# Feed-forwards with token roots in two parts and the last group rescaled by tile, and softmax attention's inner groups written out on VectorE and ScalarE

## What was changed

In a feed-forward the aggregates and roots are made for the first 8 tiles, then the aggregates of 24 tiles before the first scales and of 32 before the first rounding; the other roots follow the second group's scales. ScalarE waits for them before group 2. The last group's rescale is done by tile, and PE's transposes wait for one more tile each. In the feed-forward ahead of the attention the last batch of raw statistics has 18 tiles in place of 28; the attention's own start makes the rest. In the attention, the loop over groups 1 to 14 is written out on VectorE and ScalarE, and both take z of the next group after the projection of the same unit, not before it. GpSimd, PE and the DMA queue keep their loops.

```diff
+    def aggregate(self, v, first, count):
+        for r in range(first, first + count):
+            ins = v.bn_aggr(self.mv[:, r, :], self.stats[:, r, :])
+        return ins
+
+    def roots(self, v, chain, first, count):
+        span = slice(first, first + count)
+        chain.link(v.tensor_scalar(self.var[:, span], self.mv[:, span, 1], self.eps, None, ALU.add))
+        rsqrt(v, chain, self.rstd[:, span], self.var[:, span], self.tmp[:, span])
...
-RAW_BESIDE_END = (8, 12, 28)
+RAW_BESIDE_END = (8, 12, 18)
+FIRST_TILES, TILES_BESIDE_SCALES = 2 * GT, 24
...
             chain.link(v.memset(ln.tmp[:], 0.0))
-            ln.statistics(v, chain, None, first_part=1)
-            v.scalar_tensor_tensor(shift[:], ln.mv[:, :, 0], -1.0, ln.rstd[:], ALU.mult, ALU.mult).then_inc(stats_ready, 1)
+            chain.link(ln.aggregate(v, 0, FIRST_TILES))
+            ln.roots(v, chain, 0, FIRST_TILES)
+            shifts(0, FIRST_TILES)
+            ln.aggregate(v, FIRST_TILES, TILES_BESIDE_SCALES)
             z_scales(0)
+            rest = FIRST_TILES + TILES_BESIDE_SCALES
+            chain.link(ln.aggregate(v, rest, TILES - rest))
             z_round(0)
             z_scales(1)
+            ln.roots(v, chain, FIRST_TILES, TILES - FIRST_TILES)
+            shifts(FIRST_TILES, TILES - FIRST_TILES)
...
+            def h_rescale_by_tile(i):
+                for r in range(GT):
+                    pool.wait_ge(h_rounded, i * GT + (r + 1))
+                    pool.wait_ge(h_turned, (i - 1) * GT + (r + 1))
+                    quant_h.rescale(pool, hq[:, 0:GT * INNER], r, GT).then_inc(hq_ready, 1)
             groups_in_order(pool, body)
-            h_rescale(GROUPS - 1)
+            h_rescale_by_tile(GROUPS - 1)
...
+                if isinstance(i, int) and i * GT == FIRST_TILES:
+                    act.wait_ge(stats_ready, 2)
...
             def h_turn(i, r):
+                if r == 0 or not there(i, 1):
+                    pe.wait_ge(hq_ready, i + (min(r + 2, GT) if not there(i, 1) else 1))
                 if r == 0:
-                    pe.wait_ge(hq_ready, i + 1)
...
@@ attention, VectorE
                 for k in range(GROUP_UNITS):
                     g, j = quad_of(k), k % UNITS
-                    if k == Z_UNIT + 1 and ahead:
-                        keep_low_z(i + 1)
                     if k + 3 < GROUP_UNITS or ahead:
                         biased_max(*unit_behind(i, k, 3))
                     if has_slot(g, j // 2, ahead):
                         (keep_low_second if j % 2 else keep_low_first)(*projection(i, g, j // 2))
+                    if k == Z_UNIT + 1 and ahead:
+                        keep_low_z(i + 1)
...
-            loop_groups(v, 1, GROUPS - 1, lambda i: body(i, False, True))
+            for i in range(1, GROUPS - 1):
+                body(i, False, True)
@@ attention, ScalarE
-                    if k == Z_UNIT + 1 and ahead:
-                        take_high_z(z_use(i))
                     if has_slot(g, j // 2, ahead):
                         (take_high_second if j % 2 else take_high_first)(*projection(i, g, j // 2))
+                    if k == Z_UNIT + 1 and ahead:
+                        take_high_z(z_use(i))
...
-            loop_groups(act, 1, GROUPS - 1, lambda i: body(i, False, True))
+            for i in range(1, GROUPS - 1):
+                body(i, False, True)
```

More of the change, by code:

```diff
@@ L1253, in round_back, with rescale @@
         return v.scalar_tensor_tensor(steps, sized, ROUND, steps, ALU.max, ALU.subtract, reverse1=True)
-    def rescale(self, eng, out):
-        return eng.tensor_tensor(self.blocked(out), self.blocked(self.steps[:]), self.per_block(self.scale[:], self.blocks), ALU.mult)
+    def rescale(self, eng, out, part=0, parts=1):
+        at, size, blocks = self.width // parts * part, self.width // parts, self.blocks // parts
+        scale = self.scale[:, part * blocks:(part + 1) * blocks]
+        return eng.tensor_tensor(self.blocked(out[:, at:at + size]), self.blocked(self.steps[:, at:at + size]), self.per_block(scale, blocks), ALU.mult)
 class Fp4Weights:
@@ L1438, in _, with shifts @@
                 ln.raw(v, 0, TILES, x_res)
+            def shifts(first, count):
+                span = slice(first, first + count)
+                v.scalar_tensor_tensor(shift[:, span], ln.mv[:, span, 0], -1.0, ln.rstd[:, span], ALU.mult, ALU.mult).then_inc(stats_ready, 1)
             chain.link(v.memset(ln.tmp[:], 0.0))
-            ln.statistics(v, chain, None, first_part=1)
-            v.scalar_tensor_tensor(shift[:], ln.mv[:, :, 0], -1.0, ln.rstd[:], ALU.mult, ALU.mult).then_inc(stats_ready, 1)
+            chain.link(ln.aggregate(v, 0, FIRST_TILES))
+            ln.roots(v, chain, 0, FIRST_TILES)
+            shifts(0, FIRST_TILES)
+            ln.aggregate(v, FIRST_TILES, TILES_BESIDE_SCALES)
             z_scales(0)
+            rest = FIRST_TILES + TILES_BESIDE_SCALES
+            chain.link(ln.aggregate(v, rest, TILES - rest))
             z_round(0)
             z_scales(1)
+            ln.roots(v, chain, FIRST_TILES, TILES - FIRST_TILES)
+            shifts(FIRST_TILES, TILES - FIRST_TILES)
             def raw_for_attention(n):
@@ L2208, in body @@
                     g, j = quad_of(k), k % UNITS
+                    if has_slot(g, j // 2, ahead):
+                        (take_high_second if j % 2 else take_high_first)(*projection(i, g, j // 2))
                     if k == Z_UNIT + 1 and ahead:
                         take_high_z(z_use(i))
-                    if has_slot(g, j // 2, ahead):
-                        (take_high_second if j % 2 else take_high_first)(*projection(i, g, j // 2))
                     if k + 2 < GROUP_UNITS or ahead:
```

## What the kernel has to compute

```python
def fp4_quant_dequant(x):                     # along the last dim, blocks of 16
    xb = x.reshape(shape[:-1] + (shape[-1] // BLOCK, BLOCK))
    scale = jnp.max(jnp.abs(xb), axis=-1, keepdims=True) / 6.0
    scale = jnp.maximum(scale, jnp.float32(1e-12))
    xn = xb / scale
    idx = jnp.searchsorted(_MID, jnp.abs(xn))
    q = _GRID[idx] * jnp.sign(xn) * scale
    return q.reshape(shape)

def _L1_ffn_ref(x, w_gate, w_up, w_down):     # inner width 352
    h = jax.nn.silu(fp4_linear(x, w_gate)) * fp4_linear(x, w_up)
    return fp4_linear(h, w_down)              # fp4_linear quantises both operands

def _L1_attn_ref(hidden_states, w_q, w_k, w_v, w_o, rel_bias_table):   # 16 heads of 64, sequences of 256
    scores = jnp.einsum('bhqd,bhkd->bhqk', q, k) + position_bias
    attn = jax.nn.softmax(scores.astype(jnp.float32), axis=-1)
    ctx = jnp.einsum('bhqk,bhkd->bhqd', attn, v)
    return ctx.reshape(B, S, INNER) @ w_o

x = x + 0.5 * _L1_ffn_ref(_layernorm(x), ...)
x = x + _L1_attn_ref(_layernorm(x), ...)
x = x + 0.5 * _L1_ffn_ref(_layernorm(x), ...)
```

## Where the time went without the edit

| what | value |
|---|---|
| median of 3 runs | 2718.13 us (2717.69 to 2720.15) |
| the profiled execution's own time | 2718.58 us |
| its span | 2716.7 us |
| busy: DVE (VectorE) | 2188.3 us, 81% |
| busy: PE (TensorE matmul) | 2008.3 us, 74% |
| busy: POOL (GpSimd) | 1787.0 us, 66% |
| busy: ACT (ScalarE) | 1713.1 us, 63% |
| mean granted TensorE clock | 0.915 |

### Its profile

One profiled execution on the slowest core, in us unless ns is written; L12 is line 12 of the kernel. 1 busy time (PEld: TensorE's weight loads), 2 busy tenths in 40 slices (PEclk: granted clock), 3 DMA queues, 4 the chain that ended last, 5 costly groups with the idle time before them and its releaser, 6 DMA issues. The chain is left out here.

```text
span 2716.7 us, 65517 instructions
## 1 busy us (share of the span) xinstructions
PE 2008.3 (74%) x15627; PEld 1459.7 (54%) x15627; DVE 2188.3 (81%) x8123; ACT 1713.1 (63%) x4680; POOL 1787.0 (66%) x2408
## 2 busy tenths in 40 slices
PE   2329996584318998038868989898999898995887
PEld 2319886363318887016654555555555555553565
DVE  5427998686426999579989999999999999996897
ACT  3216553453215554246549999999999999994564
POOL 5765777003774777335637888888888888884555
PEclk9999998796559999569989999999999999997899
DMA  5134443402133443520005755555555555563000
GB/s 180 53 84 124 128 130 98 134 0 109 52 81 114 129 127 112 173 66 0 0 1 110 139 130 128 135 135 133 135 133 131 132 135 132 133 135 74 16 20 27
DMA packets 703426, 272.51 MB, mean 100 GB/s; under 512 B 560020, under 2 KB 688852, under 8 KB 702468
## 3 DMA queue, kind: packets, MB, share of 16 engines
q1 hardware_dynamic: 680628, 229.75, 34.6%
q0 software_dynamic: 17408, 35.82, 4.2%
q10 hardware_dynamic: 5200, 4.84, 0.6%
HBM read 59.31 MB, written 44.24 MB: 38 GB/s over the span
## 5 line engine op out<-in xcount | busy, mean ns | idle before, releaser
L2182 ACT ACTIVATE p_prob<-p_neg,p_neg_max 128x256 f32<-128x256 f32 x1024 | 509.0, 503 | 8.8 <-DVE p_neg_max L2075 8.7
L1032 POOL DMA_INDIRECT results_by_token<-p_e_result,p_e_slot x288 | 283.6, 985 | 156.8 <-DVE p_e_result L975 80.3
L2075 DVE CUSTOM_DVE_ANT_0 p_neg<-p_s_ps,top_bias 128x256 f32<-128x256 f32 x1024 | 380.8, 407 | 0.0
L2275 POOL TENSOR_TENSOR p_parts<-p_prob,p_parts 128x512 f16<-128x512 f32 x320 | 368.9, 1162 | 0.0
L2268 POOL TENSOR_SCALAR p_prob<-p_prob,p_inverse 128x256 f32<-128x256 f32 x640 | 328.7, 527 | 40.2 <-DVE p_inverse L2081 40.1
L2308 PE MATMUL p_o_ps<-p_probT,p_val 128*128 128x256 f16 x1024 | 282.9, 276 | 77.2 <-DMA p_probT<-p_parts 76.8
L718 POOL DMA_INDIRECT rows_by_expert<-p_r_z,p_r_target x256 | 247.5, 967 | 125.1 <-issue 104.8
L869 PE MATMUL p_e_o_ps<-p_w,p_e_hT 128*128 x2304 | 281.5, 275 | 0.4 <-issue 0.4
L2309 PE MATMUL p_o_ps<-p_probT,p_val 128*128 128x256 f16 x1024 | 279.4, 273 | 0.0
L2310 PE MATMUL p_o_ps<-p_probT,p_val 128*128 128x256 f16 x1024 | 279.4, 273 | 0.0
L869 PEld LDWEIGHTS p_e_o_ps<-p_w,p_e_hT 128*128 128x128 f32 x2304 | 268.4, 192 | 4.0 <-issue 2.1
(11 more groups left out here) (280 smaller groups left out, 5607.1 us busy)
## 6 DMA issues: line engine op xcount, KB each, us to landing
p_e_z<-rows_by_expert SPq DMA_DIRECT2D x144, 129.0 KB
p_e_affine<-p_affine SPq DMA_DIRECT2D x144, 128.0 KB, 2.0
p_got<-results_by_token SPq DMA_DIRECT2D x64, 256.0 KB, 2.9
p_e_b<-p_b SPq DMA_DIRECT2D x144, 64.0 KB
p_probT<-p_parts SPq DMA_TRANSPOSE x512, 2.8
results_by_token<-p_e_result,p_e_slot POOLq DMA_INDIRECT x288
p_r_w<-in_w SPq DMA_DIRECT2D x2, 2048.0 KB, 7.8
p_w<-in_w SPq DMA_DIRECT2D x2, 2048.0 KB, 12.0
```

Source lines behind the costliest of these rows:

```text
L1032: pool.indirect_dma_start(dram_results, bass.IndirectOffsetOnAxis(ap=slot[q][:, t:t + 1], axis=0), result[q % 2][:, t, :], None).then_inc( ...
L2075: ins = v.tensor_tensor_reduce(neg[k % NEGS][:, t, :], s_ps[k % SCORES][:, t, :], bias[:, t, h, :], -1.0 / SCORE_SCALE, HUGE, ALU.add, ALU ...
L2182: ins = act.activation(prob[k % PROBS][:, t, :], neg[k % NEGS][:, t, :], ACT.Exp, bias=neg_max[k % NEGS][:, t:t + 1], scale=-1.0, accum_ou ...
L2275: pool.tensor_tensor(parts[k % PROBS][:, LOW, :, :], prob[k % PROBS][:], parts[k % PROBS][:, HIGH, :, :], ALU.subtract)\
```

## Forecast, written ahead of the run

VectorE and ScalarE were taken as the full engines mid-attention, 60.48 and 60.66 of 65 us busy. Savings of 24 (attention), 8 (feed-forward starts) and 1 (end) sum to 33 us: 2685 us forecast, 2669 to 2706.

## Timing with the edit

The edit saved 1.3% of the run time.

The kernel after took 2683.57 us (median of 4 runs, 2682.69 to 2685.14), against 2718.68 us for the kernel before in the same session (2717.69 to 2720.15). The ratio is 0.9868, 95% interval 0.9853 to 0.9882. The profiled executions have spans of 2716.7 and 2683.3 us. Cut at VectorE's first instruction of each feed-forward and at ScalarE's table load of the attention, they differ as follows.

The account below looks back on a forecast made before the run.

Parts of the forecast that it names:

- The first wait: Softmax attention, first projection of a group: ScalarE's issue wait at 13 jumps back vanishes when written out, 18 us saved.
- The second: Softmax attention: VectorE's 18.3 us wait for z's high part is filled with other work; half of up to 18 us counted.
- 3 us for waits that only move: Softmax attention: 3 us taken off the gain for waits that only move, leaving about 24 us.
- The starts of the feed-forwards: First normalisation of each feed-forward: eight tiles' aggregates need 0.54 us, not 4.32; saves 3.8 us each, about 8 us.
- At the end: End of each feed-forward: rescaling by tile removes PE's idle 1.27 us before the last group's transposes; 1 us in the sum.
- what the ten moved statistics give back: First feed-forward: ten raw statistics moved into the attention's start give back the gain from rescaling by tile there.
- The way to the other side: Attention, 14 groups: fetching straight code stalls VectorE or ScalarE 3.5 us a group; about 2728 us; chance of slower 0.06.

## Looking back

### Why the prediction was right

The main cause of the gain is the softmax attention. Two waits at fixed places of every group were removed there, on engines that were each busy 93% of the time: the attention took 25.3 us less of 33.4 us in the span (1076.7 to 1051.4 us), a group 63.4 us in place of 65.4. The larger part is ScalarE's jump back, 17.6 us of the 35.1 us by which the medians differ; z's place is 9.7 us. The kernel went from 2718.68 to 2683.57 us; 2685 was forecast, 2669 to 2706. That the total came within 2 us is in part luck: in the profiled executions the three changed stages lost 36.1 us together, where 33 were forecast, and the untouched stretch was 2.7 us longer. Undone one at a time, the parts of the change come to 36.7 us by the medians (17.6, 9.7, 6.7 and 4.4, less 1.7), so they leave nothing large unexplained.

- The first wait was ScalarE's 1.4 us after each of 13 jumps back, forecast at 18 us. Putting ScalarE's loop back alone cost 17.6 us (2701.14 us). The size was right. The prediction left open which of the two written-out engines earned it. It is ScalarE alone: with VectorE back in its loop the time stayed at 2682.49 us. VectorE's and PE's jumps take 0.3 us, ScalarE's took 3.0 us, and half of that was hidden behind issued work.
- The second was VectorE's wait for z, 18.3 us, of which half was counted, 9 us. Putting z back ahead cost 9.7 us. The reason given was that PE's next projection starts later. It fits: PE's wait for z is 17.8 us, and 10.6 us with z ahead. VectorE's waits for the second bank's high parts are 40.4 us against 22.6 us as well; how the lost half divides between the two was not tried.
- The forecast took off 3 us for waits that only move. That was not needed: the two experiments alone add up to 27.3 us (17.6 and 9.7). The attention lost 25.3 us although its start was 2.0 us longer by the ten raw statistics (from ScalarE's table load to the shift, 10.8 us before and 12.75 after). The groups alone therefore lost about 27 us, against 24 forecast.
- The starts of the feed-forwards were forecast at nearly 4 us each, 8 in all. Making all roots at once again cost 6.7 us in the median (5.2 by each session's ratio to the kernel before), and 4.1 and 2.7 us in the two feed-forwards of the profiled execution. The mechanism is that 8 tiles' aggregates and roots take 3.1 us ahead of the first normalisation, where 64 took 7.4. The forecast counted only the aggregates, 3.8 us; they gave 3.7 (4.32 to 0.64 us), and the roots, which work on 8 columns in place of 64, another 0.6.
- At the end, rescaling the last group whole cost 1.3 us in either feed-forward in the trace, 4.4 us in the medians and 2.4 us by the ratios. The forecast was 1.27 us for each, less what the ten moved statistics give back in the first. They do give back: with 28 tiles of statistics in the first feed-forward's last batch, as before, the kernel took 1.7 us less (2681.91 us). There the last add comes about 1 us later and the attention's start is 2 us shorter.
- The way to the other side was that straight code stalls while it is fetched. Its price, 3.5 us a group, was an assumption of which no row of the kernel before shows anything, and its sum left out the reserve of 3 us. On VectorE and ScalarE no such stall shows, nor on GpSimd (2679.46 us with its groups written out too). But something like it is real on this chip: with PE's groups written out as well the time was 2708.21 us, and the attention 26 us longer than after. So all of the attention's gain, and 25 of the 35 us in all, would have gone had the change included PE.

ScalarE's jump is dear, as far as the traces show, because the code at its target is fetched again: in the kernel before, the queue of instructions starts a packet 1.3 us after each of its 13 branches back, and ScalarE goes on 1.6 us behind the packet's start. The experiments say the same. On VectorE, a jump over one group's code took 0.3 us and one over two groups' code 3.1 us; the instruction queue moved 83 and 127 packets, and the kernel took 2697.68 us in place of 2682.49. With ScalarE looped, the queue moved 150 packets, and 108 with it written out (VectorE written out in both). The Trainium skill, in "Runtime: NRT & Kernel Launch", section "Instruction fetch mechanics", says that a taken branch whose target is outside a window of two pages has to wait for a fetch; these runs agree.

Open is why ScalarE's body of 338 recorded instructions jumps dearly and VectorE's of 351 cheaply. The same section counts the window in pages, so where a loop's code begins could decide it; that was not tried.

### What to carry to other kernels

Look at the first instruction of a loop's turn on each engine: an idle time put down to issue, as often as the loop jumps, is the price of that jump, and the distance from the branch to the loop's next register instruction gives its whole length. Write out the loop on the engine that shows it and is on the path, and measure each engine alone: here ScalarE gave 17.6 us and VectorE nothing, and with PE, which has the most instructions a turn, and GpSimd written out too, the attention was 26 us longer. Between two busy engines, move work that needs the other's fresh result behind work that doesn't, and don't count the whole wait: here half of it was gained, and waits further on grew.

### What the hardware showed that was not expected

- Jumps back on the same kernel differ tenfold: 0.3 us on VectorE (351 recorded instructions a turn) and on PE (1051, weight loads and matmuls both counted), 3.0 us on ScalarE (338). Over two groups' code they took 3.1 us on VectorE and 3.5 us on ScalarE.
- Straight code on PE was dear: with its 14 groups written out, 50 more packets on the queue q8, single issue waits of up to 2.9 us, and 26 us more, while straight code on VectorE, ScalarE and GpSimd together cost nothing that shows. The Trainium skill, in "Runtime: NRT & Kernel Launch", section "Instruction fetch mechanics", holds fetching to be hidden because instructions are issued more slowly than they are filled in; on PE, in this kernel, these numbers speak against it.
- A dear jump need not be called issue in the profile. On VectorE, in a loop of two groups a turn, five of the idle times at the jump were put down to a ScalarE instruction that had long been done (11.3 us in 5), and one to issue (2.7 us).
